# Input loads reordered with two new semaphores, and setup work moved behind the first round of two stages

**Trace summary.** How to read it: one execution, slowest core, us unless ns; L and a number is a source line. 1 busy time by engine, 2 the same in 40 slices (tenths; PEclk the granted TensorE clock), 3 DMA queues, 4 the chain that set the end, 5 groups by cost and what they waited for, 6 DMA issues and landing times.

```text
span 4145.2 us, 95245 instructions
## 1 busy us (share of the span) xinstructions
PE 3731.5 (90%) x35618; PEld 2483.0 (60%) x35618; DVE 2389.2 (58%) x6957; ACT 1742.1 (42%) x4677; POOL 127.5 (3%) x234
## 2 busy tenths in 40 slices
PE   3999999999999999999977887899998899998885
PEld 1565666666666666666645565666666666666663
DVE  0334434334344343443445553788888888888887
ACT  1333434334334333343322223555555555555552
POOL 0000000000000000000000000000000000000000
PEclk9999999999999999999989998999999999999996
DMA  4100000000000000000032101000000000000000
GB/s 105 26 16 11 16 16 10 18 11 15 18 10 16 16 10 18 13 13 18 9 84 47 33 28 42 18 23 18 18 21 18 18 23 18 18 22 18 18 12 7
DMA packets 118262, 92.22 MB, mean 22 GB/s; under 512 B 35984, under 2 KB 117184, under 8 KB 117440
## 3 DMA queue, kind: packets, MB, share of 16 engines
q1 hardware_dynamic: 118208, 91.50, 8.4%
HBM read 70.47 MB, written 12.60 MB: 20 GB/s over the span
## 4 chain that ended last, share of the span: by engine, by line
issue 60%; PE 18%; DVE 14%; ACT 4%; POOL 1%; SPq 1%; DMA 1%; DVEq 0%; POOLq 0%; ACTq 0%
PE banks L1201 8%; PE banks L1193 3%; PE banks L1334 2%; ACT probs L1735 2%; DVE probs L2242 2%; DVE z L2343 2%; DVE low L2338 2%; SPq L562 1%; PE banks L1318 1%; POOL rstd L802 1%; PE banks L1428 1%; PE banks L1265 1%; DVE low_live L2348 1%; DVE low_live L2349 1%; DVE ties L2351 1%
## 5 line engine op out<-in xcount | busy, mean ns | idle before, releaser
L883 PE MATMUL banks<-cT,wkv 128*128 128x512 f32 x1024 | 511.4, 622 | 10.0 <-ACT kT L1541 4.8
L883 PE MATMUL banks<-wkv,cT 128*128 128x512 f32 x1024 | 479.8, 601 | 16.3 <-ACT v L1541 15.0
L1567 ACT ACTIVATE probs<-banks,neg_max 128x256 f32<-128x256 f32 x512 | 237.3, 470 | 402.2 <-DVE neg_max L1965 402.2
L1541 ACT ACTIVATE v<-banks 128x512 f32<-128x512 f32 x256 | 152.9, 597 | 504.4 <-PE banks L883 504.4
L1972 DVE COPY probsT<-banks 128x512 f32<-128x512 f32 x256 | 177.1, 692 | 293.6 <-PE banks L941 293.6
L1735 ACT ACTIVATE probs<-probs,neg_max 128x256 f32<-128x256 f32 x512 | 253.2, 498 | 155.7 <-DVE neg_max L2242 155.0
L883 PEld LDWEIGHTS banks<-cT,wkv 128*128 128x128 f32 x1024 | 174.4, 190 | 229.0 <-issue 195.2
L883 PEld LDWEIGHTS banks<-wkv,cT 128*128 128x128 f32 x1024 | 182.0, 190 | 183.8 <-issue 154.5
L1201 PE MATMUL banks<-ccT,wk 128*128 128x512 f32 x512 | 275.5, 666 | 3.2 <-ACT ccT L1714 3.2
L1965 DVE TENSOR_REDUCE neg_max<-banks 128x2 f32<-128x512 f32 x256 | 174.0, 690 | 151.6 <-PE banks L929 151.5
L941 PEld LDWEIGHTS banks<-ident,probs 128*128 128x128 f32 x1024 | 124.8, 141 | 154.8 <-issue 114.6
(11 more groups left out here) (296 smaller groups left out, 6947.3 us busy)
## 6 DMA issues: line engine op xcount, KB each, us to landing
c_in<-in_ctx SPq DMA_DIRECT2D x32, 512.0 KB, 3.9
cc_in<-in_ctx SPq DMA_DIRECT2D x32, 512.0 KB, 3.8
f<-in_L_ffn_f SPq DMA_DIRECT2D x8, 1024.0 KB, 10.6
x_in<-in_x SPq DMA_DIRECT2D x32, 128.0 KB, 2.0
v<-v SPq DMA_DIRECT2D x64, 64.0 KB, 2.0
x_after_a<-x_out SPq DMA_DIRECT2D x32, 128.0 KB, 1.7
xb_in<-x_after_a SPq DMA_DIRECT2D x32, 128.0 KB, 2.0
xnbT<-x_after_a SPq DMA_DIRECT2D x32, 128.0 KB, 2.1
```

The costliest lines, as they stand in the source:

```text
L883: last = pe.matmul(bank[:, cols], lhs(h), rhs(h), start=h == 0, stop=h == DH - 1)
L1541: act.activation(dst, src, ACT.Copy, **how).then_inc(fill_moved.sem, 1)
L1567: last = act.activation(probs[:, i % 2, hh, :], s_ps[:, i % 2, hh, :], ACT.Exp, bias=neg_max[:, n:n + 1], accum_out=row_sum[:, n:n + 1])
```

**Old kernel.**

| what | value |
|---|---|
| median of 3 runs | 4142.75 us |
| lowest and highest run | 4140.56 and 4144.46 us |
| the profiled execution | 4147.04 us, its span 4145.2 us |
| granted TensorE clock, mean | 0.956 of full speed |
| TensorE matmul busy | 3731.5 us, 90% of the span |
| VectorE busy | 2389.2 us, 58% |
| ScalarE busy | 1742.1 us, 42% |
| data moved by DMA | 92.22 MB in 118262 packets |

**Computes.**

```python
def _L0_xattn_ref(x, context, ln_gamma, ln_beta, w_q, w_kv, w_out, b_out, gate):
    xn = _layernorm(x, ln_gamma, ln_beta)
    q = (xn @ w_q).reshape(B, SQ, NUM_HEADS, DIM_HEAD)
    kv = context @ w_kv
    k, v = jnp.split(kv, 2, axis=-1)
    ...
    scores = jnp.einsum('bqhd,bkhd->bhqk', q * SCALE, k)
    attn = jax.nn.softmax(scores, axis=-1)
    out = jnp.einsum('bhqk,bkhd->bqhd', attn, v).reshape(B, SQ, INNER)
    out = out @ w_out + b_out
    return out * jnp.tanh(gate[0])
...
x = x + _L0_xattn_ref(_layernorm(x, axis=-1), ctx_1024, ...)
x = x + _L0_attn_ref(_layernorm(x, axis=-1), ...)
x = x + _L0_ffn_ref(_layernorm(x, axis=-1), ...)
x = x + _L1_xattn_ref(_layernorm(x, axis=-1), ctx_1024, ..., L1_xattn_rel_bias)
x = x + _L1_attn_ref(_layernorm(x, axis=-1), ...)
x = x + _L1_ffn_ref(_layernorm(x, axis=-1), L1_ffn_CB, L1_ffn_SCB, L1_ffn_bias)
```

**Patch.** The new order of loads is: the two inputs of the relative bias, the identity, the tokens of round 0, the key half of `wkv0` with a semaphore of its own (`a_keys_loaded`), then gamma, beta, the value half of `wkv0` and `wq0` on `a_front_loaded`, then the rest as before. TensorE makes the relative bias row as soon as its three first loads are in, starts round -1 on the keys alone, waits for `a_front_loaded` ahead of the values and for all weights only after round -1; ScalarE and VectorE move their own setup of stage a behind round -1 too. In stage c, VectorE does the first norm and round -2 ahead of the preparation of the weights, and TensorE waits for that preparation after round -2. The preparation's `memset` pair now counts on `c_scaled`.

```diff
--- before.py
+++ after.py
@@ -324,6 +324,8 @@
 
         c_weights_loaded = sem("c_weights_loaded")
         c_small_loaded = sem("c_small_loaded")
+        a_keys_loaded = sem("a_keys_loaded")
+        a_front_loaded = sem("a_front_loaded")
         cb_loaded = sem("cb_loaded")
         c_pads_zeroed = sem("c_pads_zeroed")
         rel_made = sem("rel_made")
@@ -375,7 +377,6 @@
         s3_made = pe_event(sem("s3_made"), 1)
         s3_moved = act_event(sem("s3_moved"), 1, whole=True)
         barred_added = dve_event(sem("barred_added"), 1)
-        restart_set = sem("restart_set")
         c_scaled = sem("c_scaled")
         c_first_copied = sem("c_first_copied")
         v3_crossed = dma_event(sem("v3_crossed"), 32)
@@ -571,13 +572,16 @@
                   .then_inc(a_ctx_loaded.sem, 16)
                 sp.dma_start(x_in[:, :], x_rows[bass.ts(r, P), :]).then_inc(a_x_loaded.sem, 16)
 
+            load(rel_bias_sb, L1x["rel_bias"])
+            load(bucket_sb, consts["bucket_of_distance"])
             load(ident[:, :], consts["ident"])
             load_tokens(0)
             halves = lambda w: w.rearrange("(h p) n -> p h n", p=P)
-            load_a(wkv0[:, :, :], halves(L0x["w_kv"]))
-            load_a(wq0[:, :, :], halves(L0x["w_q"]))
-            load_a(g0[:, :], L0x["ln_gamma"].partition_broadcast(P))
-            load_a(b0[:, :], L0x["ln_beta"].partition_broadcast(P))
+            load(wkv0[:, :, 0:INNER], halves(L0x["w_kv"])[:, :, 0:INNER], a_keys_loaded)
+            load(g0[:, :], L0x["ln_gamma"].partition_broadcast(P), a_front_loaded)
+            load(b0[:, :], L0x["ln_beta"].partition_broadcast(P), a_front_loaded)
+            load(wkv0[:, :, INNER:2 * INNER], halves(L0x["w_kv"])[:, :, INNER:2 * INNER], a_front_loaded)
+            load(wq0[:, :, :], halves(L0x["w_q"]), a_front_loaded)
             load_a(bo0[:, :], L0x["b_out"].partition_broadcast(P))
             load_a(gate0[:, :], L0x["gate"].partition_broadcast(P))
             load_a(wo0[:, :, :], halves(L0x["w_out"]))
@@ -605,8 +609,6 @@
                 load(dst, src, c_weights_loaded, **how)
 
             rel_dram = nc.dram_tensor("rel_dram", (H, SPAN), F32, kind="Internal").ap()
-            load(rel_bias_sb, L1x["rel_bias"], c_small_loaded)
-            load(bucket_sb, consts["bucket_of_distance"], c_small_loaded)
             for j in range(J):
                 load(head_gate[:, j, :], L1a["head_bias"].rearrange("(t j) -> j t", j=J)[j].partition_broadcast(P),
                      c_small_loaded, allow_slow_non_contiguous=True)
@@ -1056,6 +1058,8 @@
                 if not attend:
                     context(0)
                 heads()
+                if not attend:
+                    pe.wait_ge(a_front_loaded, 64)
                 steps = ((ahead, lambda: values(0, left, 0)), (attend, lambda: rows(1)), (attend, projection),
                          (ahead, lambda: values(1, right)), (ahead, lambda: values(2, left)), (attend, own_x),
                          (ahead, lambda: values(3, right)), (attend, own_queries_keys), (ahead, lambda: values(4, left)),
@@ -1070,13 +1074,14 @@
                 assert filled[0] == (fill_made.per - 2 * (not context_ahead) if ahead else -1)
 
 
-            pe.wait_ge(c_small_loaded, 16 * (3 + J))
+            pe.wait_ge(consts_loaded, 48)
             pe.matmul(rel_ps, rel_bias_sb, bucket_sb, start=True, stop=True).then_inc(rel_made, 1)
             pe.wait_ge(rel_moved, 1)
 
             pe.wait_ge(consts_loaded, 16)
+            pe.wait_ge(a_keys_loaded, 16)
+            round_a(-1, False, True, True)
             pe.wait_ge(a_weights_loaded, n_a_weights[0])
-            round_a(-1, False, True, True)
             with pe.Fori(0, ROUNDS - 2) as r:
                 round_a(r, True, True, True)
             round_a(ROUNDS - 2, True, True, False)
@@ -1512,10 +1517,10 @@
                     keys(1)
 
             pe.wait_ge(c_weights_loaded, n_c_weights[0])
+            round_c(-2, FIRST, ())
             pe.wait_ge(cb_loaded, 48)
             pe.wait_ge(c_scaled, 3)
             pe.wait_ge(c_setup, 3)
-            round_c(-2, FIRST, ())
             round_c(-1, SECOND, (FIRST,))
             with pe.Fori(0, ROUNDS - 3) as r:
                 round_c(r, FULL, (SECOND, FULL))
@@ -1901,23 +1906,7 @@
             for event in events["dve"]:
                 dve.sem_inc(event.sem, event.head)
 
-            dve.wait_ge(c_small_loaded, 16 * (3 + J))
-            dve.tensor_scalar(head_gate[:, :, :], head_gate[:, :, :], LEAST, None, ALU.max).then_inc(c_head_clamped, 1)
-
-            dve.wait_ge(a_weights_loaded, n_a_weights[0])
-            setup = sem("a_dve_setup")
-            dve.tensor_scalar(qscale[:, :], trace[:, :], -1.0, None, ALU.mult).then_inc(setup, 1)
-            dve.wait_ge(setup, 1)
-            dve.tensor_tensor(trace[:, :], trace[:, :], qscale[:, :], ALU.max).then_inc(setup, 1)
-            dve.wait_ge(setup, 2)
-            dve.tensor_tensor(tfac[:, :], trace[:, :], tfac[:, :], ALU.mult).then_inc(setup, 1)
-            dve.wait_ge(setup, 3)
-            dve.tensor_scalar(tfac[:, :], tfac[:, :], 1.0, 1.0, ALU.add, ALU.max).then_inc(setup, 1)
-            dve.wait_ge(setup, 4)
-            dve.reciprocal(tfac[:, :], tfac[:, :]).then_inc(setup, 1)
-            dve.wait_ge(setup, 5)
-            dve.tensor_scalar(qscale[:, :], tfac[:, :], D ** -0.5, None, ALU.mult).then_inc(a_setup, 2)
-            dve.wait_ge(a_setup, 3)
+            dve.wait_ge(a_front_loaded, 64)
 
             def round_a(r, attend, ahead, context_ahead):
                 steps, norms = {"cross": 0, "own": 0}, [0]
@@ -2078,6 +2067,22 @@
                 assert steps == {"cross": dve_step.per * ahead, "own": dve1_step.per * attend}, steps
 
             round_a(-1, False, True, True)
+            dve.wait_ge(c_small_loaded, 16 * (1 + J))
+            dve.tensor_scalar(head_gate[:, :, :], head_gate[:, :, :], LEAST, None, ALU.max).then_inc(c_head_clamped, 1)
+            dve.wait_ge(a_weights_loaded, n_a_weights[0])
+            setup = sem("a_dve_setup")
+            dve.tensor_scalar(qscale[:, :], trace[:, :], -1.0, None, ALU.mult).then_inc(setup, 1)
+            dve.wait_ge(setup, 1)
+            dve.tensor_tensor(trace[:, :], trace[:, :], qscale[:, :], ALU.max).then_inc(setup, 1)
+            dve.wait_ge(setup, 2)
+            dve.tensor_tensor(tfac[:, :], trace[:, :], tfac[:, :], ALU.mult).then_inc(setup, 1)
+            dve.wait_ge(setup, 3)
+            dve.tensor_scalar(tfac[:, :], tfac[:, :], 1.0, 1.0, ALU.add, ALU.max).then_inc(setup, 1)
+            dve.wait_ge(setup, 4)
+            dve.reciprocal(tfac[:, :], tfac[:, :]).then_inc(setup, 1)
+            dve.wait_ge(setup, 5)
+            dve.tensor_scalar(qscale[:, :], tfac[:, :], D ** -0.5, None, ALU.mult).then_inc(a_setup, 2)
+            dve.wait_ge(a_setup, 3)
             with dve.Fori(0, ROUNDS - 2) as r:
                 round_a(r, True, True, True)
             round_a(ROUNDS - 2, True, True, False)
@@ -2188,32 +2193,6 @@
             dve.wait_ge(phase_b_done, 4)
 
 
-            dve.wait_ge(c_head_exp, 1)
-            dve.wait_ge(cb_loaded, 48)
-            dve.wait_ge(c_weights_loaded, n_c_weights[0])
-            dve.tensor_scalar(head_gate[:, :, :], head_gate[:, :, :], 1.0, None, ALU.add).then_inc(c_setup, 1)
-            dve.tensor_scalar(avg_inv[:, :], avg_inv[:, :], 1e-6, None, ALU.max).then_inc(c_setup, 1)
-            dve.tensor_scalar(cb_scale[:, :], cb_scale[:, :], 1.0 / 127.0, None, ALU.mult).then_inc(c_scaled, 1)
-            dve.wait_ge(c_scaled, 1)
-            dve.tensor_tensor(cb[:, :, :], cb[:, :, :], bc(cb_scale[:, :], 1, DH), ALU.mult).then_inc(c_scaled, 1)
-            dve.tensor_scalar(wo3[:, :, :], wo3[:, :, :], 0.5, None, ALU.mult).then_inc(c_scaled, 1)
-            dve.tensor_scalar(wv3[:, :, :], wv3[:, :, :], 0.5, None, ALU.mult).then_inc(c_setup, 1)
-            dve.memset(restart[:, :, :], 1.0).then_inc(restart_set, 1)
-            dve.wait_ge(restart_set, 1)
-            dve.memset(restart[:, :, 0:1], 0.0).then_inc(restart_set, 1)
-            dve.wait_ge(c_setup, 3)
-            dve.tensor_scalar(neg_floor[:, :, :], head_gate[:, :, :], -LEAST_IMP, None, ALU.mult).then_inc(c_setup, 1)
-            dve.reciprocal(avg_inv[:, :], avg_inv[:, :]).then_inc(c_setup, 1)
-            dve.wait_ge(c_setup, 5)
-            dve.reciprocal(head_gate[:, :, :], head_gate[:, :, :]).then_inc(c_setup, 1)
-            dve.wait_ge(c_setup, 6)
-            dve.tensor_tensor(var_gate[:, :, :], head_gate[:, :, :], head_gate[:, :, :], ALU.mult).then_inc(c_setup, 1)
-            dve.wait_ge(c_setup, 7)
-            dve.tensor_scalar(var_gate[:, :, :], var_gate[:, :, :], K_BASE / SQ ** 3, avg_inv[:, :], ALU.mult, ALU.mult).then_inc(c_setup, 1)
-            dve.wait_ge(c_setup, 8)
-            dve.wait_ge(restart_set, 2)
-            dve.wait_ge(c_pads_zeroed, 1)
-
             def round_c(r, now, before):
                 n, m = r + 2, r + 1
```

(25 more changed lines are left out.)

**Forecast.** The kernel's start was taken as bound by loads, not TensorE, and the crossing of v as setting the gain: 25 - 5 - 2 = 18 us in stage a plus 4 us in stage c, 4142.75 - 22 = 4121 us, range 4109 to 4134.

**After the run.** Change in run time: -0.24%.

| kernel | median | runs | lowest to highest | ratio to before, 95% interval |
|---|---|---|---|---|
| before | 4141.18 us | 13 | 4137.78 to 4144.58 us | |
| changed | 4132.37 us | 13 | 4125.20 to 4134.61 us | 0.9976 [0.9967, 0.9984] |

By the ratio the change is worth 9.9 us (0.0024 x 4141). The profiled execution of the changed kernel took 4129.27 us, its span 4127.5 us.

A forecast was written before the change was run, and what follows sets the result against it.

The forecast's parts named there:

- The first round starts near 12 us: Stage a's start: first round near 12 us, round 0 near 63 us, some 47 us sooner than before.
- The crossing of v sets the gain of stage a: Round 0 of stage a: SyncE reaches the crossing at 146 us, 25 us sooner; TensorE would want it near 121 us.
- The queue stalls a few microseconds behind the small constants: SyncE's queue in stage a: stalls behind small constants still in flight, a guess of 5 us off the 25 us.
- TensorE loses 2 us as it restarts after the long wait: Round 0 of stage a: some 2 us lost as TensorE restarts after a wait of 25 us, a guess.
- Stage c saves 4 us: Stage c's start: norm first saves about 5.5 us, the preparation gives back 1 to 2 us, making 4 us.
- the price of the preparation behind round -2: Stage c: the preparation of the weights, placed behind round -2, gives back 1 to 2 us.
- The strongest way to no change: Stages a and c: constants hold SyncE or copies slow, preparation eats stage c's gain; 4137 us or more, within 0.2% chance 0.05.
- SyncE not issuing past the constants until 60 us: Stage a: SyncE held until the small constants land; with slower copies, 7 us or less of stage a's gain left.
- The copies running slower beside the first rounds: Stage a: row copies slow beside the first rounds; with SyncE held, 7 us or less of stage a's gain left.
- main sum: Whole kernel: 18 us from stage a plus 4 us from stage c, 22 us, giving 4121 us.

**Why the prediction was right in direction and held the time, but gave twice the gain.**

The forecast was faster by 22 us (4121 us, range 4109 to 4134). The kernel became faster by 9.9 us, ratio 0.9976 [0.9967, 0.9984], median 4132.37 us.

**The main cause of the outcome.** The change starts the first round some 50 us sooner, but the own attention of round 0 needs a DMA (the crossing of v between partition halves) that SyncE issues behind all loads of stage c's weights and 128 row copies of the relative bias. That DMA went out only 5.65 us sooner (165.27 us against 170.92), while TensorE came to it 43.7 us sooner (124.70 us against 168.35), and so it waits 43.30 us, where it had waited 5.28 us. The changed kernel took 4132 us; with the row copies moved behind the transfers of rounds 0 to 3 it took 4088 us, 44 us less, which within the intervals is the whole wait. In the kernel before, the same move gave only 8.7 us. So the early start is real and the order of one DMA queue took nearly all of it back.

**The first round starts near 12 us: right.** TensorE's first transposes began at 10.43 us (62.0 us before). The context of round 1 was transposed at 63.23 us (108.93 us before), so round 0 began 45.7 us sooner, forecast 47.

**The crossing of v sets the gain of stage a: right.** The forecast was that TensorE would come to this DMA at 121 us and find it not yet issued. It came at 124.7 us and waited 43.30 us for it.

**The queue stalls a few microseconds behind the small constants: wrong, and this is the step that failed.** The queue's path to the crossing of v was forecast without the stall at 146 us, 25 us sooner than before, and the stall was sized at 5 us by a guess. SyncE reached the load of x for round 1 at 44.84 us instead of the forecast 42.5, and needed 120.4 us from there to the crossing where it had needed 103.5 us. Together that is 19 us in place of 5, and 25 - 19 leaves the 5.6 us that were measured, where stage a's gain had been forecast at 18 us. The culprit is visible in the trace: four loads of head_bias, each of which reads four values 16 bytes apart for 128 partitions, are 2048 packets of 4 bytes. They crawl through the queue at 1580 packets in 14 us with the DMA engines 5% busy, and until they are gone the load of x holds SyncE for 10.85 us and the first weights of stage c for another 2.89 and 5.85 us, together 17.4 us more than the 0.35, 0.69 and 1.18 us that the three took before. With the same bytes read as whole runs, in another order (a quarter of the packets), the crossing went out at 148.37 us, near the 146 us forecast without a stall, and the kernel took 4117 us. Before the change the same packets had done their harm elsewhere: TensorE did not start until the last of them had landed, at 60.24 us, and SyncE, which waited for TensorE's first transposes until 64.09 us, then issued into an empty queue. The change took these packets out of TensorE's way and left them in SyncE's. The landing time of 18.7 us for 0.5 KB stood in the trace of the kernel before; it was read as the date of one constant and not as the time in which the queue is blocked.

The Trainium skill, "DMA: Bandwidth & Descriptors", section "Queues, rings and completion order", says that every DMA of SyncE runs on one row of rings and that each engine consumes its descriptors in ring order. The trace agrees: the context of round 1, issued behind the constants, landed after 19.2 us, where the same load takes 3.9 us on the median. The Trainium skill, "DMA: Bandwidth & Descriptors", section "Why a DMA increments its semaphore by 16 and not by 1", says that one descriptor moves one contiguous run. The trace agrees in its packets: taking the gaps out of the runs left 1536 packets fewer, 2048 less 512. The landing of these loads fell with it, from 13.8 to 4.1 us.

**TensorE loses 2 us as it restarts after the long wait: wrong.** The 16 matmuls of the second group of queries behind the wait took 3.78 us, at a granted clock of 0.50 (1.2 GHz), against 1.95 us at 1.00 (2.4 GHz) for such a group just ahead of the wait. But in the kernel before, after a wait of only 5.28 us, they took 3.73 us at 0.53. The loss is real, but it was already there, and so it takes nothing from the gain.

**Stage c saves 4 us: right in size.** The norm ahead of the preparation brings ScalarE's first copy of the context from 7.76 to 2.09 us behind the tokens' arrival. That change alone, made in the kernel before, gave 4.1 us (0.4 to 7.9); the price of the preparation behind round -2, forecast at 1 to 2 us, was not resolved. Stage a's 5.6 us and these 4.1 us make 9.7 of the 9.9 us measured.

**The strongest way to no change** had three parts. SyncE not issuing past the constants until 60 us, with 7 us or less left of stage a's gain, was the right mechanism and nearly the right size: SyncE was held from 44.84 to 64.5 us, and 5.6 us were left. The copies running slower beside the first rounds did not come true: the 128 took 82.53 us, against 83.99 us before. Nor did stage c lose its gain as far as the runs resolve it, and so the time is 4132 us and not 4137. The main sum should have taken its stall from the first part.

**What to carry to other kernels.**

When a start is moved forward, follow the one queue that issues the DMAs through the first full round: what stands in program order ahead of the first transfer that the round itself needs sets the end, and prologue work of a later stage belongs behind it. A load that lands late for its size (18.7 us for 0.5 KB) is a load that blocks the queue; as soon as anything useful is to be issued behind it, its whole flight must be counted. Count packets, not bytes: a broadcast of values with gaps makes one packet for each value and partition.

**What the runs showed of the hardware that had not been expected.**

- Packets of 4 bytes went through the queue at about 110 in a microsecond (1580 in 14 us) with the engines 5% busy. With the head biases in packets of 16 bytes the rate was much the same (366 in the 3 us from 41.5 us, 5.7% busy), so that fewer packets were done sooner. What limits them is not shown by these runs. Loads issued behind them block SyncE itself, up to 10.85 us for one instruction that takes 0.35 us otherwise.
- TensorE came back at the lower clock after a wait of 5.28 us as after one of 43.30 us, and the group of 16 matmuls behind it cost the same, 3.73 and 3.78 us (granted clock 0.53 and 0.50). With the row copies moved and so no wait there, that group took 2.05 us and the 64 small matmuls of the own attention's outputs ahead of it 1.12 us instead of 1.91 us, both at a granted clock of 1.00.
